# Keys' third part on VectorE, maxima turned later, turned sums read earlier: a two-layer cross-attention kernel

**Profile.** One profiled execution on the slowest core, in us unless ns is written; L12 is line 12 of the kernel. 1 busy time (PEld: TensorE's weight loads), 2 busy tenths in 40 slices (PEclk: granted clock), 3 DMA queues, 4 the chain that ended last, 5 costly groups with the idle time before them and its releaser, 6 DMA issues.

```text
span 940.3 us, 22316 instructions
## 1 busy us (share of the span) xinstructions
PE 884.1 (94%) x8507; PEld 635.6 (68%) x8507; DVE 648.2 (69%) x1626; ACT 463.2 (49%) x974; POOL 91.4 (10%) x73
## 2 busy tenths in 40 slices
PE   5799999999998999999999989999999999879996
PEld 4366666667567988988888746666666665545553
DVE  4769999889962433233234567898888886468997
ACT  3356576757544221111122327566665574468884
POOL 1100110010100000000000001001001000014442
PEclk9789999999988999999999979999999998899999
DMA  6767777676745434444342574565754543000001
GB/s 155 150 145 160 152 163 149 139 149 150 152 123 165 176 135 164 147 138 175 137 139 102 99 149 79 108 140 113 166 107 83 117 79 62 2 1 1 18 18 35
DMA packets 106711, 109.20 MB, mean 116 GB/s; under 512 B 22735, under 2 KB 98059, under 8 KB 106507
## 3 DMA queue, kind: packets, MB, share of 16 engines
q1 hardware_dynamic: 103291, 105.84, 46.5%
q10 hardware_dynamic: 3316, 1.95, 0.8%
HBM read 60.32 MB, written 1.64 MB: 66 GB/s over the span
## 4 chain that ended last, share of the span: by engine, by line
PE 68%; DVE 18%; ACT 5%; issue 4%; DMA 3%; SPq 0%; POOL 0%; DVEq 0%; ACTq 0%
PE st_ps L979 11%; PE rows_ps L885 8%; PE st_ps L901 7%; PE st_ps L964 6%; PE rows_ps L964 6%; PE o_ps L918 5%; DVE rowmax L1332 4%; PE st_ps L771 3%; PE st_ps L775 3%; PE o_ps L829 3%; PE a_ps L837 3%; DMA stack<-mT 2%; DVE expert_w L1605 2%; PE a_ps L868 2%; DVE expert_w L1626 2%
## 5 line engine op out<-in xcount | busy, mean ns | idle before, releaser
L1332 DVE TENSOR_REDUCE rowmax<-rows_ps 100x1 f32<-100x361 f32 x512 | 247.6, 525 | 59.7 <-PE rows_ps L885 59.1
L575 ACT ACTIVATE probs<-st_ps 128x400 f32<-128x400 f32 (+1 forms) x384 | 165.4, 511 | 112.3 <-PE st_ps L901 111.9
L885 PE MATMUL rows_ps<-stack 96*128 96x361 bf16 x512 | 135.9, 335 | 15.9 <-DVE rowmax L1332 9.1
L492 POOL TENSOR_TENSOR parts<-krest,parts 128x722 bf16<-128x722 f32 x32 | 47.5, 1483 | 728.4 <-ACT parts L548 728.4
L979 PE MATMUL st_ps<-expert_w,stack 128*100 x512 | 116.0, 379 | 0.0
L901 PE MATMUL st_ps<-stack 99*128 99x100 bf16 x1536 | 99.5, 215 | 6.9 <-DMA stack<-mT 5.3
L901 PEld LDWEIGHTS st_ps<-stack 99*128 99x128 bf16 x1536 | 87.3, 102 | 26.1 <-DMA stack<-mT 6.8
L885 PEld LDWEIGHTS rows_ps<-stack 96*128 96x128 bf16 x512 | 42.1, 101 | 92.2 <-DVE rowmax L1332 41.5
L648 ACT ACTIVATE stack<-stack 128x800 f32<-128x800 f32 x32 | 27.9, 870 | 143.1 <-DVE stack L1400 143.1
L979 PEld LDWEIGHTS st_ps<-expert_w,stack 128*100 128x100 f32 x512 | 83.0, 167 | 22.5 <-issue 0.5
L918 PE MATMUL o_ps<-probs,v 128*32 128x100 f32 (+1 forms) x3072 | 93.3, 260 | 0.0
(11 more groups left out here) (166 smaller groups left out, 1343.9 us busy)
## 6 DMA issues: line engine op xcount, KB each, us to landing
stack<-parts SPq DMA_DIRECT2D x256, 172.9 KB, 4.4
stack<-in_e_w SPq DMA_DIRECT2D x21, 1024.0 KB, 5.0
parts<-in_e_w SPq DMA_DIRECT2D x11, 1024.0 KB, 5.1
expert_w<-in_e_w SPq DMA_DIRECT2D x16, 512.0 KB, 4.6
context<-in_ctx SPq DMA_DIRECT2D x32, 192.0 KB, 3.6
context<-in_ctx SPq DMA_DIRECT2D x32, 78.8 KB, 2.9
context<-in_ctx SPq DMA_DIRECT2D x32, 64.0 KB, 2.3
expert_w<-in_f_w SPq DMA_DIRECT2D x2, 1024.0 KB, 6.5
```

The lines of the kernel that those rows point to most:

```text
L492: pool.tensor_tensor(parts[n % 2][:, 5, :, S:SW], krest[:], parts[n % 2][:, 3, :, S:SW], ALU.subtract)\
L575: act.activation(probs[c % P_BUFS][0:rows, kt, :], st_ps[0:rows, kt, 0:CHUNK * S], ACT.Exp, scale=SCALE).then_inc(exp_done, 1)
L885: pe.matmul(rows_ps[:, j, 0:SC], stack[r][0:SROWS, of_head(h, 0, 128)], stack[r][0:SROWS, of_head(h, S, SC)], start=True, stop=True).then_ ...
L1332: dve.tensor_reduce(rowmax[:, h:h + 1], rows_ps[0:S, j, 0:SC], AX.X, ALU.max)\
```

**Old kernel.**

- time, median of 3 runs: 939.67 us
- profiled execution, its own time: 942.33 us
- span of the profiled execution: 940.3 us, mean granted clock 0.963
- busy over the span: TensorE, VectorE, ScalarE, GpSimd: 94%, 69%, 49%, 10%
- busy from 62 to 250 us (layer 0's attention, 188 us): TensorE 185.49, VectorE 169.18, ScalarE 123.72, GpSimd 17.53 us
- busy from 550 to 770 us (layer 1's attention, 220 us): TensorE 213.38, VectorE 181.42, ScalarE 133.72, GpSimd 17.53 us
- GpSimd's subtraction, line 492: 32 of 1483 ns
- VectorE's remainder of the keys, line 1277 (128 x 722, f32) at 149.99 us: 0.90 us
- ScalarE's second part of the keys, line 548: 32 of 1421 ns

**Computes.**

```python
q = (x @ Wq.T).reshape(B, N, H, d).transpose(0, 2, 1, 3)          # B=16, N=100, H=16, d=16
kv = (y @ Wkv.T).reshape(B, N2, 2, H, d).transpose(2, 0, 3, 1, 4)  # N2=361
k, v = (kv[0], kv[1])
attn = jnp.einsum('bhnd,bhmd->bhnm', q * scale, k)
attn = jnp.where(pad_mask[:, None, :, None], attn, jnp.float32(-1000000000.0))
attn = jax.nn.softmax(attn, axis=-1)
out = jnp.einsum('bhnm,bhmd->bhnd', attn, v)
x = x + jnp.tanh(g_xattn[0]) * out     # layer 1 has biases and a projection out as well
```

**Change tried.** VectorE makes the keys' third part for the batches projected in steps 0 to 13 of each layer, in the following step, between the first and the second pair of row maxima; GpSimd keeps it for the first two batches of each layer. TensorE turns the maxima behind the third block of values instead of ahead of the turn of the normalised rows, and ScalarE reads them accordingly later. ScalarE reads layer 1's turned sums before the keys' second part instead of after it.

```diff
                 for n in range(LAYERS * B):
+                    if n % B >= AHEAD:
+                        continue
                     pool.wait_ge(k2_made, n + 1)
                     pool.tensor_tensor(parts[n % 2][:, 5, :, S:SW], krest[:], parts[n % 2][:, 3, :, S:SW], ALU.subtract)\
                         .then_inc(k3_made, 1)
...
                     if rows:
                         read_v(b, 0)
                         read_v(b, 1)
-                    if attend:
-                        max_rows(m)
                     if project:
                         read_xnT(n)
                     if 9 <= s < 9 + FIRST:
                         read_early(layer, s - 9)
                     if rows:
                         read_v(b, 2)
+                    if attend:
+                        max_rows(m)
...
+                    if finish and layer == 1:
+                        read_oT(f)
                     if project:
                         second_k(n)
-                    if finish and layer == 1:
-                        read_oT(f)
...
                     if rows:
                         project_v(b, (0, 1))
                         row_scores(b, 0)
-                    if attend:
-                        turn_max(m)
+                    if project:
+                        turn_xn(n, early)
+                    if s == B - 1 and layer == 0:
+                        spread_weights(0)
+                    if rows:
+                        project_v(b, (2,))
                     if s == B:
                         if layer == 0:
                             first_product(0, (0,))
                         else:
                             hidden_tile(0)
-                    if project:
-                        turn_xn(n, early)
-                    if s == B - 1 and layer == 0:
-                        spread_weights(0)
-                    if rows:
-                        project_v(b, (2,))
+                    if attend:
+                        turn_max(m)
+                    if rows:
                         row_scores(b, 1)
...
+                def third_k(n):
+                    dve.wait_ge(k2_made, n + 1)
+                    dve.tensor_tensor(parts[n % 2][:, 5, :, S:SW], krest[:], parts[n % 2][:, 3, :, S:SW],
+                                      ALU.subtract).then_inc(k3_made, 1)
...
                         row_max(b, 0)
                     if late is not None:
                         add_to_x(late, 2)
+                    if 1 <= s < B - 1:
+                        third_k(b + 1)
                     if rows:
                         row_max(b, 1)
```

More of the change, by code:

```diff
@@ L1062, in step @@
                         project_v(b, (2,))
+                    if s == B:
+                        if layer == 0:
+                            first_product(0, (0,))
+                        else:
+                            hidden_tile(0)
+                    if attend:
+                        turn_max(m)
+                    if rows:
                         row_scores(b, 1)
```

**Effect.** Change in run time: +0.39%.

The changed kernel takes 941.77 us (median of 18 runs, 938.96 to 948.37) against 939.33 us for the kernel before (18 runs beside them, 934.23 to 942.64): a ratio of 1.0039, 95% interval 1.0021 to 1.0057. It is slower by four tenths of a per cent.

What follows compares the result with a forecast made beforehand. TensorE was taken to set the end in the two attention stages. From 939.7 us, minus 11 (turn), minus 4 (turned sums), plus 4 (maxima's transfer), gives about 929 us; 8 times in 10 between 916 and 943 us.

Steps and rivals of the forecast that it cites:

- VectorE's cast was held up by GpSimd's subtraction: Attention stages: cast takes 1.38 us against about 0.17 for its neighbours; TensorE's turn of the maxima waits 0.51 us behind it.
- VectorE would pay about 0.90 us for the subtraction: Subtraction of 722 elements moved to VectorE: costs about 0.90 us of the 1.2 freed, leaving some 0.3 us per step.
- The gain at the turn: TensorE's turn of the maxima: 0.3 to 0.5 us saved per step, 8 to 14 us in 28 steps.
- The gain from reading the turned sums sooner: Layer 1's projection out, which waits 6.5 us in 10 steps for ScalarE: perhaps 0.3 us back per step, 4 in all.
- the transfer of the maxima: Issued about 1.2 us later, with the stack's transfers just behind: about 3 us long, a loss of 2 to 4 us in all.
- The strongest way to the other side: Maxima's transfer keeps 4.28 us, scores wait about 1 us in each of 28 steps: 955 us; slower by over 0.5% had 0.20.

Runs made afterwards that it cites:

- The freed cast alone: The kernel before with only VectorE making the keys' third part, maxima and turned sums handled where they were: 937.9 us, ratio 0.9972.

**Why the prediction was wrong.**

The main cause of the outcome: in nine steps, steps 9 to 12 of each layer and step 2 of layer 0, the small transfer that brings the row maxima into the stack was issued within 0.1 us of the first of the eight bulk transfers into it. Then 4.5 to 4.7 us passed until the scores could start, instead of 3.13 to 3.17 us, and TensorE stood still 1.1 to 1.2 us each time, 10.3 us in all. This was tested by one wait in the sync engine's program that keeps the bulk transfers some 0.8 us behind the small one: all nine waits went, and the changed kernel, 941.77 us, then took 932.01 us, with the same work on every compute engine.

Point by point:

- That VectorE's cast was held up by GpSimd's subtraction was right: with that work gone it took 0.17 us instead of 1.38. The Trainium skill, "SBUF — State Buffer", section "Who interferes with whom", describes a port pair that the two engines share and that one of them holds for a whole instruction; the trace agrees, since the cast started 0.12 us after the subtraction and ended within 0.04 us of it.
- That VectorE would pay about 0.90 us for the subtraction was right (0.895 us, mean of 28), and that this would cost nothing by itself was right too: with that part alone the kernel took 937.9 us, a little under before.
- The gain at the turn, 0.3 to 0.5 us in each of 28 steps, was too high. Where the transfers did not meet, a step of layer 0 fell from 15.13 to 14.82 us, which is 0.31 us. In layer 1 the later turn with the bulk transfers held back gave 0.14 us a step (67.78 to 67.21 us over four). Over 28 steps that is some 6 us, an estimate, and not 11. The later turn is enough for it: with GpSimd keeping the subtraction, the steps of layer 0 were as short. The freed cast alone gave 0.16 us a step in layer 0 and nothing in layer 1 (67.80 us over the same four).
- The gain from reading the turned sums sooner, forecast at 4 us, was about right. The changed kernel and the kernel with the later turn alone, both with the bulk transfers held back, differ by 0.42 us per step of layer 1, which is 5.9 us over 14 steps. Their times differ by 6.2 us in the medians (932.01 against 938.24) and by 3.3 us in the ratios to the kernel before beside them (0.9939 against 0.9974, intervals that overlap). They differ in who makes the third part too, but their steps of layer 0 are alike.
- The step that failed is the one on the transfer of the maxima: that the bulk transfers "now start later too, just behind it", so that it would take about 3 us and cost 2 to 4 us in all. It held in steps 3 to 8 of both layers, with leads of 0.28 to 0.78 us and no wait, but the order of the two issues was read from no row. It is set by two engines: the maxima by TensorE's turn, the bulk by VectorE's subtraction. In steps 9 to 12 TensorE has 0.59 us of other work ahead of the turn; the turn came 0.42 us later in the step, the subtraction did not, and the lead was gone. Those eight steps became 2.84 us (layer 0) and 1.76 us (layer 1) longer than before instead of some 1.45 and 2.43 us shorter, as they are with the bulk held back.
- The strongest way to the other side, that the small transfer keeps its 4.28 us and the scores wait about 1 us, was the right mechanism, but it was priced for all 28 steps, at 955 us (its own terms, 939.7 - 11 - 4 + 28, give 953); it took hold in ten, the nine and step 1 of layer 1.
- One loss was not foreseen: from the last keys of layer 0 to the first of layer 1 the changed kernel took 268.09 us, against 265.11 and 263.25 us in two traces of before. There TensorE waited 2.85 us for the routing weights, a small transfer behind the experts' weights, and then 4.00 us for the last maxima. Spreading the routing weights later took 1.3 us off the first wait and left the time at 941.51 us: the others grew. The stretch took 267.0 to 268.0 us in the traces of all five other edits too, those with VectorE's third part alone and with the later turn alone among them, at a granted clock of 0.80 to 0.83 from 250 to 300 us, against 0.83 and 0.86 in the two of before. What makes it longer stays open.

That 932.01 us with the bulk held back is close to the 929 us of the forecast is in part luck: the smaller gain at the turn and the loss between the layers are about made up by the larger gain from the sums, the cost of the small transfer that fell away, and a shorter start of layer 0 (41.31 us from the first batch's keys to the fourth's, against 44.42 us), which goes with the granted clock there (0.81 against 0.62).

The Trainium skill, "DMA: Bandwidth & Descriptors", section "Queues, rings and completion order", says that the transfer engines serve the queues that have work for them in turn, a packet at a time. A small transfer on a queue of its own then still shares the engines with the bulk, which the longer waits bear out: 4.5 to 4.7 us beside the bulk, 2.53 us in a quiet stretch. Why starting together was worse than starting 1.8 us behind is shown by no run here.

**What to carry to other kernels.**

Where a small transfer on the critical path and bulk transfers are released by different engines, read from the timeline which is issued first in every kind of step, not in one: a lead of 0.28 us or more saved 1.1 us of TensorE in each step here. Make the order sure with a wait for something that comes just behind the small one; moving work that releases bulk transfers moves the collisions too. And a held-up instruction is worth only what the engine that waits for it can use: taking a hold of 1.2 us off VectorE, for 0.9 us of new work there, shortened a step by 0.16 us in one layer and by nothing in the other.

**What was not expected of the hardware.**

The time from the issue of the maxima's transfer (9.4 KB) to its use did not grow steadily with the bulk ahead of it. With the first bulk transfer 0.28 or 0.78 us behind, no scores waited and they began 3.14 us after the issue. With both issued together it was 4.56 us. With the bulk 1.81 us ahead it was 3.85 us, the scores still waiting. In a quiet stretch of the kernel before it had taken 2.53 us. The lead does not settle it alone: with the bulk 0.09 us behind, the scores waited in step 2 of layer 0 (4.59 us) and did not in step 2 of layer 1 (3.14 us); and with the bulk 0.77 us behind they waited once (4.64 us), where 512 KB for an expert had been issued 1.5 us ahead.
